# Second graph convolution: bias as a 65th contraction row, four aggregate buffers, the norm's scale and shift on ScalarE

## The edit

Only the pass n = 1 does other work; in all four passes `agg` has four buffers in place of two, and the scan of group g waits for the product of g-4 in place of g-2. In n = 1 the bias row is stored as row 64 under the 64 rows of the weights, the factor `degree` is loaded by DMA straight into row 64 of the `agg` buffer, and one matmul with 65 contraction rows stands in place of the pair. The norm's scale and shift move from VectorE (step lag 3) to ScalarE (step lag 4), just ahead of the scaled copy of the same group.

```diff
@@ -187,8 +187,10 @@
         c.minus_prelu = sb("minus_prelu", [P, 1])
         c.ones = sb("ones", [P, P])
         c.gcn_w = [sb(f"gcn_w{n}", s) for n, s in enumerate(([P, HID2], [HID2, HID2], [P, D], [P, D]))]
+        c.w2_bias = sb("w2_bias", [HID2 + 1, HID2])
         c.gcn_b = [sb(f"gcn_b{n}", [P, 1]) for n in range(4)]
-        c.l2_row, c.l3_row1, c.l3_row2 = (sb(n, [P, D]) for n in ("l2_row", "l3_row1", "l3_row2"))
+        c.l2_row = sb("l2_row", [P, HID2])
+        c.l3_row1, c.l3_row2 = (sb(n, [P, D]) for n in ("l3_row1", "l3_row2"))
         c.eps = sb("eps", [P, 1])
 
 
@@ -296,8 +298,9 @@
             at = HID2 if n == 1 else 0
             width = HID2 if n < 2 else D
             column(a[b], c.gcn_b[n][at:at + width, :])
+        loads.append((c.w2_bias[0:HID2, :], a["L2_gnn_W2"]))
+        loads.append((c.w2_bias[HID2:HID2 + 1, :], a["L2_gnn_b2"].rearrange("(o n) -> o n", o=1)))
         on_all(a["L2_gnn_b1"], c.l2_row[:, 0:HID2], HID2)
-        on_all(a["L2_gnn_b2"], c.l2_row[:, HID2:D], HID2)
         on_all(a["L3_gnn_b1"], c.l3_row1[:, :], D)
         on_all(a["L3_gnn_b2"], c.l3_row2[:, :], D)
 
@@ -1473,7 +1476,8 @@
     flow = slice(None, None, -1)
     entry = slice(0, 1)
     norm_lag = 2
-    bias_row = (c.l2_row[0:1, 0:HID2], c.l2_row[0:1, HID2:D], c.l3_row1[0:1, :], c.l3_row2[0:1, :])[n]
+    own_bias = n == 1
+    bias_row = (c.l2_row[0:1, :], None, c.l3_row1[0:1, :], c.l3_row2[0:1, :])[n]
     root_degree = r.rdeg2 if weighted else r.rdeg3
     sum_scale = e.out2 if weighted else e.dinv3
     residual_table = t.x2 if weighted else t.x3
@@ -1499,9 +1503,9 @@
         src_rows, own_rows = (sb(m, [P, TILES * wide]) for m in ("src_rows", "own_rows"))
         src_scaled, summed = (sb(m, [P, TILES * wide], slots=2) for m in ("src_scaled", "summed"))
         mask = sb("mask", [P, GROUP], BF16)
-        degree = sb("degree", [1, GROUP])
         at_src = sb("at_src", [P, TILES], I32, 8)
-        agg, y = (sb(m, [P, GROUP], slots=2) for m in ("agg", "y"))
+        agg, y = sb("agg", [P, GROUP]), sb("y", [P, GROUP], slots=2)
+        degree = [x[wide:wide + 1, :] for x in agg] if own_bias else [x[:, :] for x in sb("degree", [1, GROUP])]
         rows = sb("rows", [P, TILES * (D if final else out_wide)])
         if final:
             both, res_rows, res, scaled_rows = (sb(m, [P, GROUP]) for m in ("both", "res_rows", "res", "scaled_rows"))
@@ -1536,7 +1540,7 @@
                             wait_alone(sp, S["passed"], S["n_turned"], g - 3)
                             sp.dma_start(tiles(n_rows[s][:, :]), node_rows(table, NODE0, g)).then_inc(S["n_in"][s], 16)
                         wait_alone(sp, S["passed"], S["product"], g - 3)
-                        sp.dma_start(degree[s][:, :], root_degree[bass.ds(at(g) * GROUP, GROUP)].rearrange("(o n) -> o n", o=1))\
+                        sp.dma_start(degree[s], root_degree[bass.ds(at(g) * GROUP, GROUP)].rearrange("(o n) -> o n", o=1))\
                           .then_inc(S["degree_in"][s], 16)
                     g = live(i, 1)
                     if g is not None and final:
@@ -1678,9 +1682,12 @@
                         wait_alone(pe, S["passed"], S["agg"], g + 1)
                         wait_alone(pe, S["passed"], S["degree_in"][m], landed(g, m, 4, 16))
                         wait_alone(pe, S["passed"], S["y"], g)
-                        pe.matmul(b_product[0:out_wide, :], c.gcn_w[n][:, :], agg[s][0:wide, :], start=True, stop=False)
-                        pe.matmul(b_product[0:out_wide, :], bias_row, degree[m][0:1, :], start=False, stop=True)\
-                          .then_inc(S["product"], 1)
+                        if own_bias:
+                            last = pe.matmul(b_product[0:out_wide, :], c.w2_bias[:, :], agg[m][0:wide + 1, :], start=True, stop=True)
+                        else:
+                            pe.matmul(b_product[0:out_wide, :], c.gcn_w[n][:, :], agg[m][0:wide, :], start=True, stop=False)
+                            last = pe.matmul(b_product[0:out_wide, :], bias_row, degree[m], start=False, stop=True)
+                        last.then_inc(S["product"], 1)
                     g = live(i, 0)
                     if g is not None and lane:
                         s = u % 2
@@ -1757,6 +1764,10 @@
                     if g is not None:
                         s = u
                         if n == 1:
+                            act.wait_ge(S["shift"], g + 1)
+                            if not isinstance(g, int) or g >= 4:
+                                act.wait_ge(S["res_out"][s], landed(g - 4, s, 4, 16))
+                            layernorm_apply(act, rows[s], res[s], ln[s % 2]).then_inc(S["normed"], 1)
                             act.wait_ge(S["normed"], g + 1)
                             if not isinstance(g, int) or g >= 4:
                                 act.wait_ge(S["stored"][s], landed(g - 4, s, 4, 16))
@@ -1800,14 +1811,13 @@
                         dve.wait_ge(S["scale"] if final else S["inverse"], g + 1)
                         dve.scalar_tensor_tensor(ln[s].shift[:, :], ln[s].moments[:, :, 0], -1.0, ln[s].scale[:, :],
                                                  ALU.mult, ALU.mult).then_inc(S["shift"], 1)
+                    if g is not None and n != 1:
                         dve.wait_ge(S["shift"], g + 1)
                         s4 = (u - norm_lag - 1) % 4
                         sent, each = ((S["scattered"], 16 * TILES) if to_output else
                                       (S["res_out"] if final else S["n_out"], 16))
                         if not isinstance(g, int) or g >= 4:
                             wait_alone(dve, S["passed"], sent[s4], landed(g - 4, s4, 4, each))
-                            if n == 1:
-                                wait_alone(dve, S["passed"], S["scaled_rows"], g - 3)
                         into, from_ = (rows[s4], res[s4]) if final else (n_new[s4], n_sum_rows[s4])
                         for j in range(TILES):
                             of = slice(j * D, (j + 1) * D)
@@ -1858,10 +1868,10 @@
                         begin = isinstance(g, int) and g == 0
                         dve.wait_ge(S["mask_in"][u], landed(g, u, 4, 16))
                         wait_alone(dve, S["passed"], S["turned"], g + 1)
-                        wait_from(dve, S["product"], g - 1)
+                        wait_from(dve, S["product"], g - 3)
                         wait_from(dve, S["agg"], g)
-                        dve.tensor_tensor_scan(agg[s][0:wide, flow], mask[u][0:wide, flow], b_agg[0:wide, flow],
-                                               0.0 if begin else agg[1 - s][0:wide, entry],
+                        dve.tensor_tensor_scan(agg[u][0:wide, flow], mask[u][0:wide, flow], b_agg[0:wide, flow],
+                                               0.0 if begin else agg[(u - 1) % 4][0:wide, entry],
                                                ALU.mult, ALU.add).then_inc(S["agg"], 1)
 
                 run_steps(dve, step, 4, 12, norm_lag + 1)
```

## The program it belongs to

```python
def _gcn_conv(h, W, b, src, dst, norm, n_nodes):
    h = h @ W
    msg = h[src] * norm[:, None]
    out = jax.ops.segment_sum(msg, dst, num_segments=n_nodes)
    return out + b
...
x1 = jax.nn.relu(_gcn_conv(x, W1, b1, src, dst, norm, n))     # 128 -> 64
x2 = jax.nn.relu(_gcn_conv(x1, W2, b2, src, dst, norm, n))    # 64 -> 64
return jnp.concatenate([x1, x2], axis=1)
...
x = _layernorm(x + _L2_gnn_ref(x, edge_index, edge_weight, ...), axis=-1)
```

## The kernel as it stood

| what | value |
|---|---|
| median of 3 runs | 8731.94 us |
| profiled execution | 8722.15 us, its span 8720.4 us |
| gathers of the second convolution (n = 1) | first at 6331.4 us, last at 7000.4 us |
| its scaled rows on ScalarE | first at 6369.2 us, last at 7042.7 us |
| 6500 to 6700 us: PE / DVE / ACT / POOL busy | 153.13 / 163.40 / 61.49 / 115.20 of 200 us |
| the same stretch: granted TensorE clock, DMA share | 0.50, 0.72 |

### One profiled run, no edit

One profiled execution on the slowest core, in us unless ns is written; L12 is line 12 of the kernel. 1 busy time (PEld: TensorE's weight loads), 2 busy tenths in 40 slices (PEclk: granted clock), 3 DMA queues, 4 the chain that ended last, 5 costly groups with the idle time before them and its releaser, 6 DMA issues. The chain is left out here.

```text
span 8720.4 us, 140613 instructions
## 1 busy us (share of the span) xinstructions
PE 7470.5 (86%) x25143; PEld 3850.5 (44%) x25143; DVE 6325.8 (73%) x19140; ACT 4185.7 (48%) x8728; POOL 5601.6 (64%) x6217
## 2 busy tenths in 40 slices
PE   4899997999997999979999999799977789965554
PEld 1455554444443444446666566444422245532222
DVE  7444443567666888879888889788878878865555
ACT  0466665566665777744444444455523345510000
POOL 0677775877766777655444454477665556667777
PEclk8999998999998999976666666699955589965555
DMA  1588886555554555522222222277767778853332
GB/s 28 171 252 250 252 250 207 148 167 167 163 150 143 169 169 171 162 75 73 68 72 71 69 72 71 72 225 230 224 177 183 182 223 270 269 152 105 104 105 82
DMA packets 1347019, 1350.40 MB, mean 155 GB/s; under 512 B 310215, under 2 KB 958020, under 8 KB 1346764
## 3 DMA queue, kind: packets, MB, share of 16 engines
q1 hardware_dynamic: 1203420, 1110.74, 41.8%
q0 software_dynamic: 137984, 235.27, 11.4%
q10 hardware_dynamic: 5360, 1.99, 0.1%
HBM read 828.51 MB, written 528.35 MB: 156 GB/s over the span
## 5 line engine op out<-in xcount | busy, mean ns | idle before, releaser
L990 POOL DMA_INDIRECT conv_src_rows<-t_h,conv_at_src x784 | 823.2, 1050 | 261.6 <-issue 188.4
L1745 ACT ACTIVATE gcn_y<-bank 64x512 f32<-64x512 f32 (+1 forms) x392 | 232.9, 594 | 1375.2 <-PE bank L1682 1375.2
L1228 ACT ACTIVATE conv_phi<-bank,phi_b 128x512 f32<-128x512 f32 x588 | 402.7, 686 | 523.0 <-PE bank L1107 521.8
L1667 PE MATMUL bank<-ident,gcn_summed 128*128 128x128 f32 (+1 forms) x1568 | 339.6, 357 | 358.7 <-DVE gcn_summed L1787 348.8
L1106 PE MATMUL bank<-conv_srcT,w_src 128*128 128x512 f32 x1176 | 606.9, 598 | 5.2 <-ACT conv_srcT L1196 3.9
L1107 PE MATMUL bank<-conv_ownT,w_own 128*128 128x512 f32 x1176 | 603.9, 595 | 0.0
L1682 PE MATMUL bank<-gcn_degree,l_row 1*64 1x512 f32 (+1 forms) x784 | 595.6, 849 | 0.0
L1681 PE MATMUL bank<-gcn_agg,gcn_w 128*128 128x512 f32 (+2 forms) x784 | 580.9, 833 | 0.0
L1091 PE MATMUL bank<-conv_mean,psi_w 128*128 128x512 f32 x1176 | 554.9, 594 | 2.6 <-ACT conv_convT L1274 2.6
L1145 PE MATMUL bank<-conv_psi,psi_w 128*128 128x512 f32 x1176 | 553.4, 593 | 0.3 <-ACT conv_psi L1206 0.3
L1156 PE MATMUL bank<-conv_phi,phi_w 128*128 128x512 f32 x1176 | 553.5, 593 | 0.0
(11 more groups left out here) (346 smaller groups left out, 20038.6 us busy)
## 6 DMA issues: line engine op xcount, KB each, us to landing
conv_inv<-inv_count SPq DMA_DIRECT2D x294, 256.0 KB, 5.1
t_h<-conv_rows SPq DMA_DIRECT2D x196, 256.0 KB, 3.6
t_h<-conv_n_h SPq DMA_DIRECT2D x196, 256.0 KB, 3.4
gcn_mask<-same_next SPq DMA_DIRECT2D x392, 128.0 KB, 3.6
gcn_res_rows<-t_x SPq DMA_DIRECT2D x196, 256.0 KB, 2.9
conv_mask<-same_prev SPq DMA_DIRECT2D x196, 128.0 KB
conv_n_columns<-x_columns SPq DMA_DIRECT2D x98, 256.0 KB, 5.8
conv_n_rows<-x SPq DMA_DIRECT2D x98, 256.0 KB, 5.9
```

Of the source, the lines that this page charges most:

```text
L990: pool.indirect_dma_start(rows_[:, j * D:(j + 1) * D], None, table[:, :], bass.IndirectOffsetOnAxis(ap=index[:, j:j + 1], axis=0))\
```

## A guess before measuring

The prediction took a two-group loop through three engines as the bound: 14.22 - 1.96 - 1.45 + 1.47 = 12.28 us, 0.97 us less a group, times 98 is 95 us, less 5 us, giving 8642 us (8612 to 8680).

## On the chip

Change in run time: -0.71%.

The change makes the kernel faster: 8669.11 us (8663.79 to 8676.69, 4 runs) against 8731.69 us (8731.05 to 8732.07, 4 runs), 62.6 us less, ratio 0.9929 with a 95% interval of 0.9912 to 0.9946. That lies in the range of 8612 to 8680 us, but the gain is 62.6 us where 90 us were forecast. The profiled execution took 8663.79 us, its span 8662.1 us.

What follows compares the result with a forecast made beforehand.

Steps and rivals of the forecast that it cites:

- The loop: Second convolution: waits through ScalarE, VectorE and TensorE, not one engine, set the pace; 14.22 us for two groups becomes 12.28 us.
- The bias matmul, 1.96 us off the loop at no cost for the 65th row: From VectorE's sum to ScalarE's relu: dropping the bias matmuls saves 1.96 us each; the extra contraction row costs nothing.
- The move is neutral there: From relu to the sum after its root: VectorE loses 1.45 us, ScalarE gains 1.47 us, so it stays near 9.1 us.
- the ends of the stage and waits near GpSimd's pace: Second convolution: 5 us taken off the 95 us gain for stage ends and waits that come up nearer to GpSimd's pace.
- the sum: Two groups of the second convolution: 14.22 - 1.96 - 1.45 + 1.47 = 12.28 us, 6.14 us a group.
- The buffers bring nothing of their own: Four aggregate buffers give no gain by themselves, since the scan waits for a product made a step earlier.
- The feared case: ScalarE, holding relu, norm and scaled rows, adds some 2 us of waits a group; about 8790 us; chance of slower 0.03.

## Looking back

### Why the prediction had the direction and the kind of gain, and missed a third of its size

The main cause of the 62.6 us is that the bias matmul, 1.96 us a group, is gone from a loop of waits through three engines: with the bias as the 65th row and the four buffers, but the norm left on VectorE, the kernel took 8685.13 us, 47.9 us less than before. The move of the norm to ScalarE pays only together with that: alone it made the kernel 31.0 us slower. By parts:

| kernel | time, us | less than before | first gather to last scaled rows, us |
|---|---|---|---|
| before | 8733.06 | | 711.3 |
| four aggregate buffers alone | 8727.51 | 5.3, not clear | 708.3 |
| bias row and four buffers, norm on VectorE | 8685.13 | 47.9 | 668.5 |
| norm on ScalarE alone | 8764.07 | -31.0 | 747.3 |
| both (the change) | 8669.11 | 62.6 | 651.9 |
| both, norm on ScalarE without its shift | 8653.2 | 79.9 | 633.0 |
| both, ScalarE's norm and scaled rows ahead of the relu | 8589.94 | 143.1 | 569.5 |

(Differences are to the runs of the kernel before beside each: 8731.69 us for the change, 8732.79 us for the buffers.)

**The loop: right.** The prediction said that no engine bounds this convolution, but a loop over two groups: relu, scaled rows and root on ScalarE, norm to sum on VectorE, turn and product on TensorE, 14.22 us for two groups before and 12.28 us after. The move alone took work from VectorE and still cost 31.0 us, so the path through ScalarE counts. In the changed kernel, with ScalarE's norm and scaled rows put ahead of the relu, where ScalarE had waited for TensorE anyway, the same instructions took 8589.94 us, 79.2 us less than the change. So neither TensorE's work nor GpSimd's gathers set the pace of the change.

**The bias matmul, 1.96 us off the loop at no cost for the 65th row: right.** The prediction took the bias matmul off the loop and put the 65th row at nothing. From the end of VectorE's sum to the relu was 6606.71 - 6601.56 = 5.15 us before and is 6614.01 - 6610.74 = 3.27 us after, 1.88 us less. The product and its weight load before, 6400 to 7000 us:

```profile
L1681 PE MATMUL bank<-gcn_agg,gcn_w 64*64 64x512 f32 x168 | 165.0, 1083 | 0.0
...
L1681 PEld LDWEIGHTS bank<-gcn_agg,gcn_w 64*64 64x64 f32 x168 | 24.0, 203 | 32.2 <-issue 32.2
```

and the weight load after, 6400 to 6900 us:

```profile
L1686 PEld LDWEIGHTS bank<-gcn_agg,w_bias 65*64 65x64 f32 x152 | 22.0, 207 | 29.2 <-issue 29.2
```

The product took 165.0 / 84 = 1.96 us with 64 rows and takes 1.97 us with 65; a weight load took 203 ns and takes 207 ns. The Trainium skill, page "TensorE: Matmul & The Clock Gate", section "LDWEIGHTS (loading the stationary operand)", says that the columns of a weight load set its time and not its contraction rows; by that the 65th row adds nothing to the weight load, and the trace agrees within 4 ns.

**"The move is neutral there": wrong, and this is the step that failed.** The prediction held that moving the norm leaves the length of the loop as it is: what ScalarE gains was put at 1.27 + 0.2 = 1.47 us a group and what VectorE loses at 1.45 us. Measured, ScalarE gained 1.63 us for the norm and 0.21 us for the wait on its result, 1.84 us. VectorE's part ends in its scan, which stood before at:

```profile
6607.16 1.27 DVE L1863 TENSOR_TENSOR_SCAN gcn_agg<-gcn_mask,gcn_agg,bank 64x512 f32<-64x512 bf16 x1
```

From the reciprocal to the scan it went from 6607.16 - 6602.35 = 4.81 us to 6608.69 - 6605.17 = 3.52 us, 1.29 us less; the residual, which used to follow the norm without a gap, now has 0.17 us of idle time ahead of it. So the move adds 1.84 - 1.29 = 0.55 us to the loop, and the bias matmul took off 1.88 us and not 1.96: 14.22 - 1.88 + 0.55 is 12.89 us; 12.92 us were measured. The miss is 12.92 - 12.28 = 0.64 us for two groups; half of it times 98 is 31 us. The forecast gain was 95 us, less 5 us taken off for the ends of the stage and waits near GpSimd's pace; the 95 us less the measured 62.6 us is 32 us.

The larger half of the miss, 0.36 of 0.64 us, is one operand. The prediction priced the norm by the scaled rows, which have the same shape but read one scalar for each partition (the scale), where the norm reads two (scale and shift). With the shift left out each instruction fell from 481 to 389 ns, four of them from 1.63 to 1.27 us, and the kernel from 8669.11 to 8653.2 us. The trace of before had the price: the attention layer's norms, 128x128 with the same two operands, took 479 and 483 ns in the mean, as in this line of its page:

```profile
L576 ACT ACTIVATE att_x_rows<-att_res,att_ln_shift,att_ln_scale 128x128 f32<-128x128 f32 x392 | 160.1, 479 | 5.4 <-DVE att_ln_shift L569 5.4
```

The Trainium skill, page "ScalarE: Activation LUTs", section "What ACT_TABLE_LOAD costs", gives about 93 ns for each pointer operand; the trace agrees: 481 less 389 ns is 92 ns.

**The bounds that the sum did not name.** VectorE's own order of instructions was a second bound, just under the loop. With the bias row but the norm left on VectorE the loop alone would give 14.22 - 1.96 = 12.26 us for two groups, 6.13 us a group in place of 7.11 us; the stage shows 74 scans in 500 us, 6.76 us a group, with VectorE busy for 171.81 of 200 us and no wait for the root. So 47.9 us came where the loop had promised 98 x (7.11 - 6.13) = 96 us. That is why a move that costs 31.0 us by itself brings some 15 us on top of the bias row (62.6 less 47.9 us): it takes 1.29 us from VectorE, which is the bound there, and pays with a longer loop, which is not. The parts do not add up, because each shifts the bound for the other. In the full change this second bound is not part of the miss: with the norm off VectorE and the loop opened by the reordering of ScalarE, a group took 5.64 us in the mean, well under the 6.56 us of the change.

**The buffers bring nothing of their own: not contradicted.** With the four aggregate buffers alone the kernel took 8727.51 us, ratio 0.9993 (0.9984 to 1.0003). A gain of up to 14 us is not excluded, and the 47.9 us above include it.

**The feared case, in which ScalarE takes the loop over with some 2 us more a group and the kernel gets slower: half of it happened.** ScalarE's share of the loop did grow, by 1.84 us where 1.47 us were allowed for, and alone the move made the kernel slower, by 31.0 us. With 1.88 us gone on TensorE's part the loop still came out shorter. The 8790 us given for this case do not follow from its 2 us: on top of 6.14 us they make 8.14 us a group, about 100 us more than before, some 8830 us.

### What to carry to other kernels

Before work is moved from a busy engine to an idle one, find the ring of waits that closes over several groups: an engine that is busy 58% of the time, as ScalarE is here after the change, can still be on it, and what counts is where in its order the new work stands, not how idle it is. Here the same work behind the relu cost the kernel 79 us against the same work ahead of it. Price a moved instruction by a row with the same operands, and not only the same shape. And compute the pace of each engine's own order beside that of the loop; the gain ends at the second bound.

### What the runs showed of the hardware

A ScalarE instruction on 128x128 fp32 took 389 ns with one scalar operand for each partition and 481 ns with two; four in a row took 1.27 and 1.63 us, so neighbours overlap by (4 x 389 - 1270) / 3 = 95 ns and (4 x 481 - 1630) / 3 = 98 ns. An instruction that waits for a result of its own engine started 0.21 us late on ScalarE (scaled rows after norm) and 0.22 us late on VectorE (scale after reciprocal), in every fourth step 0.40 us.

An fp32 matmul that streams 512 columns took 1.96 us for its two instructions with one contraction row as with 64, and 1.97 us with 65, at a granted clock of 0.50, which is the 1.2 GHz level. The granted clock stayed at 0.50 in the middle of this convolution in every one of these kernels, though TensorE was busy for 153 of 200 us before, 111 us after and 107 us with the bias row alone.

The 4 runs of the changed kernel lay 12.9 us apart (8663.79 to 8676.69 us) and those of the kernel before beside them 1.0 us. In the later set the kernel before lay 12.9 us apart too (8725.24 to 8738.14 us), so the spread is not put down to the change.
